# A two-layer decoder on one core: new x and statistics written in place, pair loops written out

### Which function is being tuned?

```python
x = x + time_mixing(layernorm(x))        # RWKV recurrence over 64 tokens
x = x + banded_attention(layernorm(x), ctx)   # over the 256 channels, band of 64, 8 heads of 8, gated by ctx
x = x + gated_mlp(layernorm(x))          # ternary weights, silu(gate) * up, RMS norm, projection
x = x + causal_attention(layernorm(x))   # 16 heads of 16
x = x + cross_attention(layernorm(x), ctx)    # over the 256 channels, 8 heads
x = x + routed_experts(layernorm(x))     # 8 experts, the best 2 of each token
# layernorm(x) = (x - mean(x)) / sqrt(var(x) + 1e-5), over the 256 channels
```

### What was edited?

`over` writes every pair out in Python, so that indices and the values of waits are constants. `Finish` has no xnew and no agg: the new x is written over the old one in x_now, bn_stats reads it there, bn_aggr writes mean and variance to x_stat, and GpSimd replaces the variance there by the reciprocal deviation. `keep` and its calls are gone. The same edit of `new_x` is made in the wide attentions, the gated MLP and causal attention; time mixing, which finishes x in its own way, is touched by `over` alone.

```diff
 def over(eng, n, step):
-    step(0, 0, True, False)
-    step(1, 1, False, False)
-    with eng.Fori(2, n - 3, 2) as i:
-        step(i, 0, False, False)
-        step(i + 1, 1, False, False)
-    step(n - 2, 0, False, False)
-    step(n - 1, 1, False, True)
+    for p in range(n):
+        step(p, p % 2, p == 0, p == n - 1)
...
-    def statistics(self, nc, v, p, u):
+    def statistics(self, nc, v, p):
         v.wait_ge(self.made, nth(p, 3, 1))
-        nc.vector.bn_stats(self.bst[:], self.xnew[u][:]).then_inc(self.made, 1)
+        nc.vector.bn_stats(self.bst[:], self.core.x[:, p, :]).then_inc(self.made, 1)
         v.wait_ge(self.made, nth(p, 3, 2))
-        nc.vector.tensor_scalar(self.core.x[:, p, :], self.xnew[u][:], 1.0, None, ALU.mult)
-        nc.vector.bn_aggr(self.agg[:], self.bst[:]).then_inc(self.made, 1)
+        nc.vector.bn_aggr(self.core.stat[:, p, :], self.bst[:]).then_inc(self.made, 1)
 
     def reciprocal_std(self, nc, g, p):
         g.wait_ge(self.made, nth(p, 3, 3))
-        nc.gpsimd.tensor_tensor(self.rs[:, 0:1], self.agg[:, 1:2], self.core.eps, ALU.add).then_inc(self.rstd, 1)
+        wait(g, self.rstd, nth(p, 2, 0))
+        nc.gpsimd.tensor_tensor(self.rs[:], self.core.stat[:, p, 1:2], self.core.eps, ALU.add).then_inc(self.rstd, 1)
         g.wait_ge(self.rstd, nth(p, 2, 1))
-        nc.gpsimd.tensor_tensor(self.rs[:, 1:2], self.rs[:, 0:1], self.core.mhalf, ALU.pow).then_inc(self.rstd, 1)
-
-    def keep(self, nc, v, p):
-        v.wait_ge(self.rstd, nth(p, 2, 2))
-        nc.vector.tensor_scalar(self.core.stat[:, p, 0:1], self.agg[:, 0:1], 1.0, None, ALU.mult)
-        nc.vector.tensor_scalar(self.core.stat[:, p, 1:2], self.rs[:, 1:2], 1.0, None, ALU.mult)
+        nc.gpsimd.tensor_tensor(self.core.stat[:, p, 1:2], self.rs[:], self.core.mhalf, ALU.pow).then_inc(self.rstd, 1)
...
                 def new_x(p, u):
                     v.wait_ge(biased, p + 1)
-                    nc.vector.tensor_tensor(fin.xnew[u][:], ob[:], core.x[:, p, :], ALU.add).then_inc(fin.made, 1)
-                    fin.statistics(nc, v, p, u)
+                    nc.vector.tensor_tensor(core.x[:, p, :], ob[:], core.x[:, p, :], ALU.add).then_inc(fin.made, 1)
+                    fin.statistics(nc, v, p)
...
-                    if not (isinstance(p, int) and p < 2):
-                        fin.keep(nc, v, p - 2)
                     if not first:
                         new_x(p - 1, 1 - u)
                     normal_o(p)
```

More of the change, by code:

```diff
@@ L180, in __init__ @@
         self.core = core
-        self.xnew = [core.sb(f"{name}_xnew{u}", [P, D], ctx=ctx) for u in range(2)]
         self.bst = core.sb(f"{name}_bst", [P, 6], ctx=ctx)
-        self.agg = core.sb(f"{name}_agg", [P, 2], ctx=ctx)
-        self.rs = core.sb(f"{name}_rs", [P, 2], ctx=ctx)
+        self.rs = core.sb(f"{name}_rs", [P, 1], ctx=ctx)
         self.made = core.sem(f"{name}_made")
         self.rstd = core.sem(f"{name}_rstd")
-    def statistics(self, nc, v, p, u):
+    def statistics(self, nc, v, p):
         v.wait_ge(self.made, nth(p, 3, 1))
-        nc.vector.bn_stats(self.bst[:], self.xnew[u][:]).then_inc(self.made, 1)
+        nc.vector.bn_stats(self.bst[:], self.core.x[:, p, :]).then_inc(self.made, 1)
         v.wait_ge(self.made, nth(p, 3, 2))
-        nc.vector.tensor_scalar(self.core.x[:, p, :], self.xnew[u][:], 1.0, None, ALU.mult)
-        nc.vector.bn_aggr(self.agg[:], self.bst[:]).then_inc(self.made, 1)
+        nc.vector.bn_aggr(self.core.stat[:, p, :], self.bst[:]).then_inc(self.made, 1)
     def reciprocal_std(self, nc, g, p):
         g.wait_ge(self.made, nth(p, 3, 3))
-        nc.gpsimd.tensor_tensor(self.rs[:, 0:1], self.agg[:, 1:2], self.core.eps, ALU.add).then_inc(self.rstd, 1)
+        wait(g, self.rstd, nth(p, 2, 0))
+        nc.gpsimd.tensor_tensor(self.rs[:], self.core.stat[:, p, 1:2], self.core.eps, ALU.add).then_inc(self.rstd, 1)
         g.wait_ge(self.rstd, nth(p, 2, 1))
-        nc.gpsimd.tensor_tensor(self.rs[:, 1:2], self.rs[:, 0:1], self.core.mhalf, ALU.pow).then_inc(self.rstd, 1)
-    def keep(self, nc, v, p):
-        v.wait_ge(self.rstd, nth(p, 2, 2))
-        nc.vector.tensor_scalar(self.core.stat[:, p, 0:1], self.agg[:, 0:1], 1.0, None, ALU.mult)
-        nc.vector.tensor_scalar(self.core.stat[:, p, 1:2], self.rs[:, 1:2], 1.0, None, ALU.mult)
+        nc.gpsimd.tensor_tensor(self.core.stat[:, p, 1:2], self.rs[:], self.core.mhalf, ALU.pow).then_inc(self.rstd, 1)
 def begin_loads(core, name, loads):
@@ L654, in new_x @@
                         v.wait_ge(out_mm, p + 1)
-                        nc.vector.scalar_tensor_tensor(out=fin.xnew[u][:], in0=ps[:, BANK_END, 0:D], scalar=w["b_ct"],
+                        nc.vector.scalar_tensor_tensor(out=core.x[:, p, :], in0=ps[:, BANK_END, 0:D], scalar=w["b_ct"],
                                                        in1=core.x[:, p, :], op0=ALU.add, op1=ALU.add).then_inc(fin.made, 1)
@@ L658, in new_x @@
                         v.wait_ge(normal, nth(p, 3, 3))
-                        nc.vector.tensor_tensor(fin.xnew[u][:], on[:], core.x[:, p, :], ALU.add).then_inc(fin.made, 1)
-                    fin.statistics(nc, v, p, u)
+                        nc.vector.tensor_tensor(core.x[:, p, :], on[:], core.x[:, p, :], ALU.add).then_inc(fin.made, 1)
+                    fin.statistics(nc, v, p)
                 def values(p, u):
@@ L694, in step @@
                             new_x(p - 1, 1 - u)
-                        if j == 14 and not first:
-                            fin.keep(nc, v, p - 1)
                 normalise_q(0, 0)
@@ L731, in _ @@
                 new_x(PAIRS - 1, 1)
-                fin.keep(nc, v, PAIRS - 1)
             @block.scalar
@@ L1144, in new_x @@
                     v.wait_ge(downed, idx(p, C))
-                    nc.vector.scalar_tensor_tensor(out=fin.xnew[u][:], in0=ps[:, BANK_D + u, 0:D], scalar=inv[:],
+                    nc.vector.scalar_tensor_tensor(out=core.x[:, p, :], in0=ps[:, BANK_D + u, 0:D], scalar=inv[:],
                                                    in1=core.x[:, p, :], op0=ALU.mult, op1=ALU.add).then_inc(fin.made, 1)
-                    fin.statistics(nc, v, p, u)
+                    fin.statistics(nc, v, p)
                 def step(p, u, first, last):
@@ L1169, in step @@
                                 last_part(p + 1, 1 - u)
-                            if j == 0 and not (isinstance(p, int) and p < 2):
-                                fin.keep(nc, v, p - 2)
                             if j == 3 and not first:
@@ L1188, in _ @@
                 if not moe:
-                    fin.keep(nc, v, PAIRS - 2)
                     mean_square(PAIRS - 1)
                     new_x(PAIRS - 1, 1)
-                    fin.keep(nc, v, PAIRS - 1)
             if moe:
```

### Where does the old version spend its time?

The page is one execution under the profiler, slowest core; times in us unless marked ns, Lnnn a source line. Parts: engine busy times, 40 slices in busy tenths (PEclk is TensorE's granted clock), DMA queues, the critical chain, the costliest instruction groups (busy, mean ns, idle before and its releaser), DMA issues. The chain is left out here.

```text
span 2998.1 us, 69399 instructions
## 1 busy us (share of the span) xinstructions
PE 2388.9 (80%) x22092; PEld 1498.9 (50%) x22092; DVE 2145.7 (72%) x6209; ACT 1117.4 (37%) x2520; POOL 1056.4 (35%) x1552
## 2 busy tenths in 40 slices
PE   3455538999999990899978888579999999638886
PEld 2333324555555550799966656434444444425453
DVE  5999986777777766466659999667777777515345
ACT  1222213555555541222223333145555555313222
POOL 3444442222222213466644444322222222043522
PEclk8666768999999995899999999779999999669998
DMA  3000014444444421100000000244444444022344
GB/s 98 0 0 0 0 49 89 90 85 85 85 89 83 82 49 60 79 0 0 0 1 0 0 0 0 84 95 93 92 92 92 92 92 91 1 85 78 104 135 156
DMA packets 257879, 180.49 MB, mean 60 GB/s; under 512 B 34816, under 2 KB 252064, under 8 KB 257024
## 3 DMA queue, kind: packets, MB, share of 16 engines
q1 hardware_dynamic: 246176, 156.28, 23.5%
q0 software_dynamic: 7456, 18.92, 1.8%
q10 hardware_dynamic: 4160, 4.19, 0.5%
HBM read 94.21 MB, written 83.51 MB: 59 GB/s over the span
## 5 line engine op out<-in xcount | busy, mean ns | idle before, releaser
L743 ACT ACTIVATE xattn_pr<-ps 128x384 f32<-128x384 f32 (+1 forms) x1024 | 536.6, 543 | 506.4 <-PE ps L513 234.7
L617 DVE TENSOR_REDUCE xattn_mx<-ps 128x2 f32<-128x512 f32 x512 | 341.8, 678 | 140.2 <-PE ps L479 131.9
L492 PE MATMUL ps<-xattn_qp,xattn_kp 128*128 128x192 bf16 (+1 forms) x2048 | 416.0, 264 | 4.1 <-DMA xattn_qp<-xattn_mrow 3.8
L479 PE MATMUL ps<-xattn_kp,xattn_qp 96*128 96x192 bf16 (+1 forms) x2048 | 372.6, 264 | 46.1 <-DMA xattn_kp<-xattn_rows 40.3
L613 DVE CUSTOM_DVE_ANT_0 xattn_masked<-ps,xattn_band 128x192 bf16<-128x192 f32 x1024 | 323.7, 353 | 108.0 <-DVE xattn_mx L613 47.0
L492 PEld LDWEIGHTS ps<-xattn_qp,xattn_kp 128*128 128x128 bf16 x2048 | 163.8, 98 | 284.5 <-ACT xattn_pr L743 144.8
L513 PE MATMUL ps<-xattn_pr,xattn_vs 128*32 128x256 f32 (+1 forms) x4096 | 303.6, 368 | 0.0
L513 PE MATMUL ps<-xattn_pr,xattn_ones 128*32 128x256 f32 (+1 forms) x4096 | 303.6, 368 | 0.0
L479 PEld LDWEIGHTS ps<-xattn_kp,xattn_qp 96*128 96x128 bf16 x2048 | 188.9, 99 | 83.1 <-DVE xattn_mx L617 25.5
L2488 POOL TENSOR_TENSOR attn_kmask<-attn_k,const_sb 128x1024 f32<-128x1024 f32 x64 | 154.0, 2425 | 190.0 <-ACT attn_k L2365 190.0
L495 PE MATMUL ps<-xattn_band,xattn_ident 128*128 128x192 bf16 x1024 | 211.8, 247 | 0.0
(11 more groups left out here) (312 smaller groups left out, 4736.5 us busy)
## 6 DMA issues: line engine op xcount, KB each, us to landing
xattn_rows<-xattn_parts SPq DMA_DIRECT2D x128, 192.0 KB, 2.1
xattn_qp<-xattn_rows SPq DMA_DIRECT2D x256, 96.0 KB, 3.4
xattn_kp<-xattn_rows SPq DMA_DIRECT2D x256, 96.0 KB, 3.9
xattn_rows<-xattn_parts SPq DMA_DIRECT2D x128, 128.0 KB, 2.1
moe_rows_in<-region_zero SPq DMA_DIRECT2D x6, 1677.0 KB, 7.4
moe_xb<-moe_rows_in SPq DMA_DIRECT2D x78, 129.0 KB
xattn_rows<-xattn_parts SPq DMA_DIRECT2D x128, 64.0 KB, 1.8
moe_row<-moe_rows_out SPq DMA_DIRECT2D x16, 512.0 KB, 8.3
```

Of the source, the lines that this page charges most:

```text
L479: mm = nc.tensor.matmul(ps[:, BANK_S + j % RING, mt * D:mt * D + width], qp[u][s][0:R_MAX, h, mt * P:(mt + 1) * P], kp[u][s][0:R_MAX, h, l ...
L492: mm = nc.tensor.matmul(out, kp[u][s][:, h, nt * P:(nt + 1) * P], qp[u][s][:, h, lo:lo + width], start=True, stop=not banded)
L617: ins = nc.vector.tensor_reduce(mx[s][:, h * NT:(h + 1) * NT], ps[:, BANK_S + j % RING, :].rearrange("p (m n) -> p m n", m=NT), AX.X, ALU.max)
L743: nc.scalar.activation(out, src, ACT.Exp, scale=HD ** -0.5).then_inc(exped, 1)
```

### What were the times without the change?

| what | before |
|---|---|
| median of 3 runs | 2979.65 us (2979.57 to 2985.86) |
| the profiled execution, its own time | 2999.95 us |
| its span in the trace | 2998.1 us |
| instructions in the trace | 69399 |
| busy: TensorE matmul (PE) | 2388.9 us, 80% |
| busy: VectorE (DVE) | 2145.7 us, 72% |
| busy: ScalarE (ACT) | 1117.4 us, 37% |
| busy: GpSimd (POOL) | 1056.4 us, 35% |
| instruction queues (q8 and q14) | 87 packets, 1.09 MB |

### Did it help?

New time over old: 0.9955, so close to no change.

| | before | after |
|---|---|---|
| median, same chip | 2984.48 us | 2969.26 us |
| from, to | 2979.57 to 2985.86 | 2962.53 to 2974.72 |
| ratio | | 0.9955, 95% interval 0.9946 to 0.9963 |
| the profiled execution, its own time | 2999.95 us | 2971.50 us |
| instructions in the trace | 69399 | 61373 |

What follows compares the result with a forecast made beforehand. The prediction took the tensor engine to bound the wide attentions and gated MLP, and a wait on VectorE's normalise to slow causal attention. 24 us there plus 4 us from loop ends and tails: 2980 - 28 is about 2952 us, range 2932 to 2974.

Steps and rivals of the forecast that it cites:

- Causal attention: Causal attention: without the copies the normalise ends over 1 us earlier, TensorE's 0.74 us wait per pair goes; 24 us gained.
- a chain through GpSimd's mask products: Causal attention: projection, ScalarE's evacuation, two 2.47 us mask products and second-half scores then close the cycle, limiting the gain.
- Loop ends and tails: Across the stages: loop ends and shorter stage tails add an estimated 4 us of gain.
- A shorter vector queue there frees little: Wide attentions and gated MLP: tensor engine 97.7% to 100% busy, vector engine has slack, so removed copies gain little.
- The way to end slower: Wide attentions: strongest rival, waits for issue cost 52 us, making 3004 us; chance of slower by over 0.2% was 0.08.
- late straight-line code: Wide attentions: written-out code arrives late, two mean 0.41 us tensor-engine waits in each of 64 pairs; mostly hidden behind matmuls.

### Why was the prediction right in causal attention and wrong in the sum?

**Main cause of the outcome.** The change is two changes of opposite sign. Writing x and the statistics in place gains some 29 us (the ratios to the kernel before, with loops written out, are 1.0052 with the copies and 0.9955 without). Writing out the loops takes about half of that back, through TensorE's loop over pairs in the two wide attentions, the banded and the cross attention. With TensorE's loop alone put back there, and all else as changed, the kernel took 2946.4 us, for 2969.3 us with the whole change and 2983 to 2984 us before; in the traces, 26.3 us apart, all of the difference lies in these two stages (19.0 us in cross, 7.3 in the banded attention). With the loops written out and the copies kept the kernel took 2998.5 us, 15 us more than before.

**Causal attention: right in the wait and in size.** The forecast was that the normalise which releases the next transpose of x would end earlier, that TensorE's idle time ahead of the transpose (0.74 us a pair) would go, and no more, since a chain through GpSimd's mask products closes the cycle then: 24 us. The idle time fell from 21.5 us to 0.0, and the stage from 361.3 to 335.1 us. Written-out loops alone brought the stage to 357.7 us, so 22.6 us of the 26.2 are the copies'. What closes the cycle now is not shown: TensorE's matmuls wait longest for VectorE's biased output (16.4 us in 27 pairs) and hardly for the mask products (1.1 us), but its weight loads wait 27.5 us for these, as before (28.5). The copy took 1.41 us in this stage against 0.29 us in cross attention, where GpSimd runs no such product beside it. The hold-up by GpSimd did not go: the addition that makes the new x takes 2.12 us here (2.00 before) and 0.42 us in cross attention.

The Trainium skill, on the page SBUF — State Buffer, section "SBUF: two separate sides", says that VectorE and GpSimd share a pair of ports as an exclusive lock, and that an operation of VectorE with two SBUF inputs can be blocked for the whole of a GpSimd instruction that reads SBUF. The trace agrees: the mask products take 2.5 us each, and the addition beside them is 1.7 us longer than the same one in cross attention.

**Loop ends and tails: right in sign there, larger than the 4 us of the forecast.** The traces show 1.4 us less in time mixing, 3.9 us less between causal and cross attention, and 0.7 us less in the gated MLP and the other gaps together; written-out loops alone also took 3.6 us off causal attention. The 3.9 us belong to the copies: with the loops written out and the copies kept that gap was 57.6 us, as before.

**"A shorter vector queue there frees little" in the wide attentions: true, but it was the wrong question.** This is the step that failed: in the sum, writing out the loops cost nothing in the wide attentions, where TensorE was busy nearly all the time, and entered only as a part of the 4 us gained from loop ends and tails. Written out alone, the loops cost 15 us. TensorE had no slack to lose. Before the change it already waited about 0.5 us in every pair of cross attention for the key tile, which SyncE's DMAs bring (14.6 us in 29 pairs), so a delay of SyncE's DMA issues can land on TensorE: 20.5 us of hold-ups came with 10.7 us more of TensorE's waits. Cross attention went from 596.5 to 614.9 us, the banded attention from 642.5 to 645.1.

**The way to end slower was half seen.** The forecast named late straight-line code, but priced it as TensorE's own waits for issue, two of 0.41 us in a pair, and gave slower a chance of 0.08. TensorE's matmuls show no such waits in cross attention after the change, and its weight loads wait for issue as long as before (some 200 us in all, behind running matmuls). The cost came by another way: TensorE's code went through the DMA engines as 16 KB packets (45 in 565 us of cross attention for 5 in 545 us before), SyncE's DMA issues were longer beside them (24 runs of issues over 0.25 us longer than usual, for 2 before), the key tile came late, and after some of these waits the clock fell. With SyncE's loop in the wide attentions put back alone the hold-ups stayed (2970.3 us, 23 such runs); with TensorE's put back alone they went (cross attention 595.9 us, 2 such runs, 5 packets). Of how a packet holds up the issue inside the DMA engines the traces show nothing more than this coincidence.

**The sum.** In the traces 26.2 + 3.9 us in and behind causal attention and 2.1 us elsewhere, less 18.4 and 2.6 us, leave 11 us; the timed runs show 13 to 15, about half of the 28 that were forecast. That 2969 us lies inside the range of 2932 to 2974 us is owed to the range's width: the loss that makes the difference was not in the sum. Without that loss the forecast of 2952 us is near the 2946 and 2949 us of the two kernels that keep TensorE's loop.

### What carries over to other kernels?

Before a loop is written out, ask what else goes through the DMA engines at that time, and whether a DMA chain ends on the bounding engine without slack; the code of the busiest engine is the largest new traffic. An engine that is busy 98% of a stretch says that little can be gained there, not that nothing can be lost: look at the short waits that are left, and at what feeds them. When a change has two independent parts, price each by itself; here the kernel that writes in place and keeps the loops of TensorE, ScalarE and SyncE gains 34 us (VectorE's and GpSimd's loops are written out in it), and the writing out alone costs 15.

### What did the runs show of the hardware?

- Code written out is fetched while the kernel runs, in packets of 16 KB that take 0.9 to 1.7 us on a DMA engine. With loops, no 16 KB packet was seen in cross attention between 2047 and 2544 us; after the change one came every 12.6 us on average (45 in 565 us).
- SyncE's runs of DMA issues were longer by 0.3 to 1.5 us beside such packets: 17 of the 21 runs inside which one started, after the change. With TensorE's loop kept, and 25 packets of up to 8 KB in cross attention, only 2 runs were longer by over 0.25 us.
- TensorE's granted clock fell to 1.2 GHz for 3.4 us, some 1.6 us after TensorE had waited 1.93 us. Of three waits of 1.58 us in the same stage two were followed by such a fall and one was not; in the kernel with the loops written out and the copies kept a wait of 2.02 us was not, and one of 1.79 us was.
- VectorE's waits for issue in the banded attention (500 to 1080 us) were 39.3 us in 30 times with its loop, mostly one of 1.4 us in each pair, and 0.7 us in 2 times with the loops written out and the copies kept. The loop's body has two pairs, so they are not its end alone; what they are stays open. The stage did not become shorter by it (646.8 us for 642.5).
